# Twelve of 24 weight tiles are split in the first group of the main loop instead of in the front

## The edit

The front now splits 12 tiles (0 to 3 of the first attention, and the eight of ff_w1): one in each group, and four after them, as before. The other 12 (4 to 7 of the first attention, all eight of the second) are split in group 0 of the main loop: SyncE loads the raw tile into a buffer that is free then (a half of the second x buffer or of hat), ScalarE writes the high part right into the ring place at the end of slot s for tile s + 5, GpSimd the low part, TensorE waits for the split in place of the load, and SyncE stores the tile from the ring for the later groups.

```diff
+        IN_FRONT = [0, 1, 2, 3] + list(range(2 * HP, CUTS))
-        SHARE = [2, 2, 3, 3, 3, 3, 2, 2]
+        SHARE = [1] * G
-        LATE = range(sum(SHARE), CUTS)
+        LATE = range(sum(SHARE), len(IN_FRONT))
...
+        FRESH = [4, 5, 6, 7] + list(range(2 * HP, 3 * HP))
...
+                    if n - NR in FRESH:
+                        p = fresh_at(n - NR)
+                        sp.wait_ge(tile_stored[p % CR], 16 * (p // CR + 1))
+                    if n in FRESH:
+                        dst = fresh_raw(n).rearrange("p (w k n) -> p w k n", w=2, k=DK)
+                        if n == FRESH[0]:
+                            sp.wait_ge(raw_lo, len(pieces))
+                        elif n == 2 * HP:
+                            sp.wait_ge(z_started, 1)
+                        elif n == 2 * HP + 1:
+                            sp.wait_ge(lane_turned, 3)
+                        for w, cols in enumerate(raw_sources(i)):
+                            sp.dma_start(dst[:, w], cols).then_inc(rawt_loaded[fresh_at(n) % RT], 16)
...
+                def store_fresh(n):
+                    p = fresh_at(n)
+                    sp.wait_ge(tile_cut, p + 1)
+                    sp.dma_start(cut_tiles[tile_of(n)], as_f32(tile_flat[n % NR])).then_inc(tile_stored[p % CR], 16)
...
+                def fresh_lo(n):                      # GpSimd
+                    p, (hi, lo) = fresh_at(n), fresh_parts(n)
+                    pool.wait_ge(tile_cut, p)
+                    pool.wait_ge(cut_hi, p + 1)
+                    lo_of(pool, lo, fresh_raw(n), hi, tile_cut)
...
                 def slots(g):
                     x2_apply(g)
+                    if g == 0:
+                        fresh_lo(FRESH[0])
...
                     add_bias(z[:, :, :], hat[:, :, :], BO1).then_inc(z_started, 1)
+                    if g == 0:
+                        for n in FRESH[1:HP // 2]:
+                            fresh_lo(n)
                     for q in range(2):
                         power(lane_slice(q))
                         pool.wait_ge(lane_normed, 4 * g + q + 1)
                         zl = z[:, BT * q:BT * (q + 1), :]
                         add_bias(zl, zl, BO2).then_inc(bo2_added, 1)
+                        if g == 0 and q == 0:
+                            for n in FRESH[HP // 2:]:
+                                fresh_lo(n)
...
+                def fresh_hi(n):                      # ScalarE
+                    p, (hi, lo) = fresh_at(n), fresh_parts(n)
+                    act.wait_ge(rawt_loaded[p % RT], 32 * (p // RT + 1))
+                    act.activation(hi, fresh_raw(n), ACT.Copy).then_inc(cut_hi, 1)
...
                     o_hi(g, s)
+                    if g == 0 and s + 5 in FRESH and s + 5 > FRESH[0]:
+                        fresh_hi(s + 5)
...
                 def tile_in(n):                       # TensorE
-                    pe.wait_ge(tile_loaded[n % NR], 16 * (n // NR + 1))
+                    if n in FRESH:
+                        pe.wait_ge(tile_cut, fresh_at(n) + 1)
+                    else:
+                        pe.wait_ge(tile_loaded[n % NR], 16 * loads_until(n))
...
-                def attention_normed(q):
+                def attention_normed(g, q):
+                    if g == 0 and q in (1, 2):
+                        dve.wait_ge(tile_cut, fresh_at(FRESH[-2] if q == 1 else FRESH[-1]) + 1)
                     apply_to(lane_tiles(lane_of(q)), of(z), of(hat), lane_normed)
```

More of the change, by code:

```diff
@@ L325, in load_raw @@
                 dst = raw_tile[i % RT].rearrange("p (w k n) -> p w k n", w=2, k=DK)
-                for w, cols in enumerate(raw_sources(i)):
+                for w, cols in enumerate(raw_sources(IN_FRONT[i])):
                     sp.dma_start(dst[:, w], cols).then_inc(rawt_loaded[i % RT], 16)
@@ L330, in store_cut @@
                 sp.wait_ge(tile_cut, i + 1)
-                sp.dma_start(cut_tiles[i], as_f32(cut_flat[i % CR])).then_inc(tile_stored[i % CR], 16)
-                if i + RT < CUTS:
+                sp.dma_start(cut_tiles[IN_FRONT[i]], as_f32(cut_flat[i % CR])).then_inc(tile_stored[i % CR], 16)
+                if i + RT < len(IN_FRONT):
                     load_raw(i + RT)
@@ L382, in front_sp, with lo_of @@
                 load_piece(j)
+        def lo_of(pool, lo, rough, hi, done):
+            n = lo.shape[1]
+            for o in range(0, n, 256):
+                last = pool.tensor_tensor(lo[:, o:o + 256], rough[:, o:o + 256], as_f32(hi[:, o:o + 256]), ALU.subtract)
+            last.then_inc(done, 1)
         def front_pool(pool):
@@ L400, in power @@
                 pool.tensor_tensor(rstd[:, :], veps[:, :], minus_half[:, :], ALU.pow).then_inc(rstd_ready, 1)
[L402 to L406, removed]
             power(0)
@@ L415, in front_pool @@
                     hi, lo = cut_parts(i)
-                    lo_of(lo, raw_tile[i % RT], hi, tile_cut)
+                    lo_of(pool, lo, raw_tile[i % RT], hi, tile_cut)
                 if 2 <= g < EARLY + 2:
@@ L419, in front_pool @@
                     pool.wait_ge(raw_hi, j + 1)
-                    lo_of(pieces[j][2], staged[j], pieces[j][1], raw_lo)
+                    lo_of(pool, pieces[j][2], staged[j], pieces[j][1], raw_lo)
         def front_act(act):
@@ L436, in piece_hi @@
                     for r in range(NR, CR):
-                        act.wait_ge(tile_stored[r], 16 * (CUTS // CR))
+                        act.wait_ge(tile_stored[r], 16 * (len(IN_FRONT) // CR))
                 act.activation(pieces[j][1], staged[j], ACT.Copy).then_inc(raw_hi, 1)
@@ L723, in build, with fresh_at, loads_until, fresh_raw @@
         PER = SL + UNITS
+        FRESH = [4, 5, 6, 7] + list(range(2 * HP, 3 * HP))
+        def fresh_at(n):
+            return len(IN_FRONT) + FRESH.index(n)
+        def loads_until(n):
+            return sum(m not in FRESH for m in range(n % NR, n + 1, NR))
+        def fresh_raw(n):
+            half = 1 - n % 2
+            return flat_tiles(xgs[1] if n < HP else hat)[:, half * 2 * DK * P:(half + 1) * 2 * DK * P]
+        def fresh_parts(n):
+            return tile_flat[n % NR][:, 0:2 * DK * P], tile_flat[n % NR][:, 2 * DK * P:4 * DK * P]
         PASSES = ((0, 0), (0, 1), (1, 0))
@@ L886, in load_tile, with tile_of @@
                             sp.wait_ge(unit_done, UNITS * h + m - SL + 1)
-                    i = (r // (2 * HP)) * HP + r % HP if r < SL else 2 * HP + (r - SL) % NF
-                    sp.dma_start(as_f32(tile_flat[n % NR]), cut_tiles[i]).then_inc(tile_loaded[n % NR], 16)
+                    i = tile_of(r)
+                    if n - NR in FRESH:
[12 more added lines that the diff above has]
+                    else:
+                        sp.dma_start(as_f32(tile_flat[n % NR]), cut_tiles[i]).then_inc(tile_loaded[n % NR], 16)
+                def tile_of(r):
+                    return (r // (2 * HP)) * HP + r % HP if r < SL else 2 * HP + (r - SL) % NF
+                def store_fresh(n):
+                    p = fresh_at(n)
+                    sp.wait_ge(tile_cut, p + 1)
+                    sp.dma_start(cut_tiles[tile_of(n)], as_f32(tile_flat[n % NR])).then_inc(tile_stored[p % CR], 16)
                 def load_ctx(g):
@@ L905, in _ @@
                 for r in range(CR):
-                    sp.wait_ge(tile_stored[r], 16 * (CUTS // CR))
+                    sp.wait_ge(tile_stored[r], 16 * (len(IN_FRONT) // CR))
                 for g in range(G):
@@ L924, in _ @@
                         load_tile(PER * g + r)
+                        if g == 0 and r - 1 in FRESH:
+                            store_fresh(r - 1)
                 store_x3(G - 1)
@@ L1148, in begin @@
                     save_qk(g, 2)
+                    if g == 0:
+                        fresh_hi(FRESH[0])
                 def feed_forward(g, more):
@@ L1585, in turn_step @@
                     elif j == 2:
-                        attention_normed(q)
+                        attention_normed(g, q)
                     elif j == 3:
@@ L1765, in feed_forward @@
                     step(8)
-                    attention_normed(3)
+                    attention_normed(g, 3)
                     gated_lo(g, 4)
```

## What the kernel has to compute

```python
x = x + _L0_xcond_ref(cond, layernorm(x), ctx, W, U)        # tanh, a softmax over the batches
x = x + _L0_ffn_ref(layernorm(x), Win, bin_, W1, b1, W2, b2, Wout, bout)

def _L1_xcond_ref(x, t, context, ...):
    h1 = adaln(x, t, norm1_w, norm1_b)
    x = mha(h1, h1, attn1_wq, attn1_wk, attn1_wv, attn1_wo, attn1_bo) + x      # 16 heads of 64
    h2 = adaln(x, t, norm2_w, norm2_b)
    x = mha(h2, context, attn2_wq, attn2_wk, attn2_wv, attn2_wo, attn2_bo) + x
    h3 = adaln(x, t, norm3_w, norm3_b)
    return glu_ff(h3, ff_w1, ff_b1, ff_w2, ff_b2) + x

x = x + _L1_ffn_ref(layernorm(x), router_w, wg, wu, wd)     # 8 experts, top 2, capacity 640
```

## Where the time went without the edit

| what | before |
|---|---|
| time, median of 3 runs | 2520.0 us (2519.92 to 2521.08) |
| the profiled execution: time, span | 2521.47 us, 2519.7 us |
| TensorE matmul busy | 2364.1 us (94%) |
| VectorE, ScalarE, GpSimd busy | 1782.8, 1501.8, 512.7 us |
| mean granted TensorE clock | 0.965 |
| stretch 50 to 100 us: TensorE busy, DMA share, GB/s | 41.36 us, 0.99, 330 |
| stretch 100 to 150 us: TensorE busy, granted clock, DMA share | 33.28 us, 0.70, 0.49 |
| stretch 250 to 300 us: TensorE busy, granted clock, DMA share | 50.00 us, 1.00, 0.27 |
| GpSimd, low parts of the front's tiles (128x256) | 40 instructions, 31.5 us, 813 ns each |
| ScalarE, high parts of the front's tiles (128x512) | 24 instructions, 14.4 us; idle before them 14.2 us, 12.2 of it for the loads of wk |

### One profiled run, no edit

How to read it: one execution, slowest core, us unless ns; L and a number is a source line. 1 busy time by engine, 2 the same in 40 slices (tenths; PEclk the granted TensorE clock), 3 DMA queues, 4 the chain that set the end, 5 groups by cost and what they waited for, 6 DMA issues and landing times. The chain is left out here.

```text
span 2519.7 us, 50783 instructions
## 1 busy us (share of the span) xinstructions
PE 2364.1 (94%) x19574; PEld 2110.6 (84%) x19574; DVE 1782.8 (71%) x4776; ACT 1501.8 (60%) x4487; POOL 512.7 (20%) x475
## 2 busy tenths in 40 slices
PE   8879999999999999999999999999999932999997
PEld 6668888889888988898898889888988831899997
DVE  5578787677777777777787777777777667454552
ACT  3466676676667666766666676667666510444442
POOL 5420111012001200110121012001200101556653
PEclk9879999999999999999999999999999965999999
DMA  8833244235322632343244225322522411234331
GB/s 279 288 100 108 85 137 153 81 93 161 125 85 85 183 111 85 110 142 125 78 150 143 85 85 169 125 83 86 176 94 92 135 67 48 88 97 118 93 78 22
DMA packets 128956, 292.78 MB, mean 116 GB/s; under 512 B 15351, under 2 KB 69835, under 8 KB 128715
## 3 DMA queue, kind: packets, MB, share of 16 engines
q1 hardware_dynamic: 121036, 278.89, 35.1%
q0 software_dynamic: 7680, 10.65, 2.4%
HBM read 263.13 MB, written 26.38 MB: 115 GB/s over the span
## 5 line engine op out<-in xcount | busy, mean ns | idle before, releaser
L1078 ACT ACTIVATE arena<-bank,nmx 128x256 f32<-128x256 f32 x1024 | 481.1, 486 | 30.4 <-DVE nmx L1531 27.3
L1084 ACT ACTIVATE arena<-bank 128x512 f32<-128x512 f32 x464 | 254.9, 597 | 282.5 <-PE bank L1311 280.8
L1281 PE MATMUL bank<-parts 128*128 128x256 f32 x3072 | 410.8, 284 | 2.5 <-DVE parts L1526 2.5
L1281 PEld LDWEIGHTS bank<-parts 128*128 128x128 f32 x3072 | 386.3, 192 | 3.9 <-DVE parts L1526 2.9
L1531 DVE TENSOR_REDUCE nmx<-bank 128x2 f32<-128x512 f32 x512 | 330.0, 679 | 28.6 <-PE bank L1302 26.9
L1540 DVE TENSOR_SCALAR arena<-arena,rrec 128x256 f32<-128x256 f32 x1024 | 324.6, 359 | 17.9
L937 POOL TENSOR_SCALAR veps<-aggr 128x2 f32<-128x2 f32 (+1 forms) x56 | 13.4, 240 | 1342.6 <-DVE aggr L1497 1120.3
L1319 PE MATMUL bank<-arena 128*64 128x256 f32 x2048 | 277.5, 392 | 8.5 <-ACT arena L1089 4.7
L1311 PE MATMUL bank<-ident,arena 128*128 128x128 f32 x2048 | 279.3, 279 | 1.6 <-DVE arena L1540 1.6
L1302 PEld LDWEIGHTS bank<-parts 64*128 64x128 f32 x3072 | 197.1, 185 | 92.0 <-issue 85.2
L1536 DVE RECIPROCAL rrec<-rsum 128x2 f32<-128x2 f32 x512 | 84.6, 165 | 249.5 <-ACT arena L1078 248.6
(11 more groups left out here) (295 smaller groups left out, 3630.7 us busy)
## 6 DMA issues: line engine op xcount, KB each, us to landing
parts<-cut_tiles SPq DMA_DIRECT2D x384, 512.0 KB, 3.5
cut_tiles<-parts SPq DMA_DIRECT2D x24, 512.0 KB, 6.4
attn<-in_L_ffn_wd_dram SPq DMA_DIRECT2D x8, 1024.0 KB, 5.7
attn<-in_L_ffn_wg_dram SPq DMA_DIRECT2D x7, 1024.0 KB, 5.1
attn<-in_L_ffn_wu_dram SPq DMA_DIRECT2D x7, 1024.0 KB, 8.5
xg<-in_x_dram SPq DMA_DIRECT2D x12, 512.0 KB, 6.4
ctx_nat<-in_ctx_dram SPq DMA_DIRECT2D x12, 512.0 KB, 4.8
out_dram<-z SPq DMA_DIRECT2D x8, 512.0 KB, 5.2
```

The lines of the kernel that those rows point to most:

```text
L1078: last = act.activation(probs[N % 2][u][:, t, :], bank[u][:, t * S:(t + 1) * S], ACT.Exp, bias=nmx[:, u, t:t + 1], accum_out=rsum[:, u, t: ...
L1084: act.activation(pT[u][:, :, :], bank[2 + u][:, :].rearrange("p (k q) -> p k q", k=BT), ACT.Copy).then_inc(pT_saved, 1)
L1281: last = pe.matmul(b[:, w * S:(w + 1) * S], tile[i][:, w, k, :], src[j][:, k, cols], start=(k == 0 and n == 0), stop=(k == DK - 1 and n == 2))
```

## Timing with the edit

About level: a run takes 0.32% less time than it did.

The kernel after takes 2512.5 us (median of 9 runs, 2511.7 to 2516.8), the kernel before 2521.1 us (median of 9 runs beside them, 2518.9 to 2522.7). The ratio is 0.9968, 95% interval 0.9958 to 0.9977: the change makes the kernel faster by 0.32%, 8.6 us between the medians. The profiled executions are 9.8 us apart: spans of 2519.7 and 2509.9 us; that of the kernel after is the fastest of its nine runs, so the traces show a little more than the medians do.

What follows compares the result with a forecast made beforehand. It took TensorE's front waits, for ScalarE's late tanh and the last small load, as the bound: 7.8 us gained less 2.5 lost gave 5.3, taken as 6 for other shortened waits: 2514.0 us, range 2508.5 to 2519.0.

Steps and rivals of the forecast that it cites:

- waits that nobody had counted: Fewer front loads were expected to shorten other waits too, so the gain was taken as 6 us instead of 5.3.
- TensorE is held when ScalarE sits in a high part that waits for its raw load: Front's groups: late tanh idles TensorE 1.40 and 2.79 us; 4.2 us would go, perhaps 1.7 us of slow matmuls.
- The last small load, which SyncE issued behind the tile stores: Behind the front's groups, TensorE waits 3.73 us for it before the sums; 2.7 us were counted as gained.
- VectorE's shifts then set the start of the sums: Before the softmax sums: the reason only 2.7 of the 3.73 us of waiting were counted as gained.
- the front's gain: Everything after the softmax sums would move up by 6.9 us surely, up to 8.6 us; 7.8 taken midway.
- 4.2 us of gaps: TensorE's idle 1.40 and 2.79 us in the front's groups, expected to go with one tile a group.
- slow matmuls: Front group after the longer gap: 16 matmuls took 5.38 us, not 3.69; perhaps 1.7 us to gain.
- A high part behind the copy that ends a slot costs nothing: Group 0: twelve high parts of 0.63 us fall where ScalarE idles 1.02 us anyway; nothing added on the path.
- In slot 18 VectorE needs a power that GpSimd computes only after the last tile's low part: 3 us, 2 of them on TensorE: Group 0, slot 18: VectorE stands about 3 us for the power; 2 us of loss charged to TensorE.
- Small collisions of GpSimd with VectorE: Added work in group 0 of the main loop was expected to cost 0.5 us through such collisions.
- The strongest way to the other side: Low parts hitting VectorE's normalisation and stores delaying loads: about 1 us in each of twelve slots, 2525 us; slower 0.10.

## Looking back

### Why the prediction was right, and which term was off

The kernel was forecast at 2514.0 us, in 2508.5 to 2519.0, faster; it took 2512.5 us. Time, range and sign held, the time in part by luck: the forecast started from 2520.0 us, the median of three runs, where nine runs gave 2521.1, and its gain of 6 us was 8.6 between the medians and 9.8 in the traces. Its terms added up to 5.3 us (7.8 gained in the front, 2.5 lost in the main loop), and 0.7 more were taken for waits that nobody had counted; measured in the traces are 11.4 gained and 1.6 lost. The terms, one by one:

- **The main cause is DMA traffic in the front, with SyncE's time to issue it.** "The front" is the part ahead of the main loop, which goes through eight groups of batches and where all 24 weight tiles were split into a high part (ScalarE) and a low part (GpSimd) and stored. From 36 to 100 us the DMA engines were busy for a share of 1.00, at 330 GB/s; the change takes 9.4 MB out of the front (12 raw tiles of 256 KB and 12 stores of 512 KB), the share falls to 0.80, and the main loop's first product starts 11.4 us earlier (148.33 to 136.92). Making twelve of the stores in the front tiny, in a kernel that still makes all 24 high and low parts there and issues as many DMA transfers, gave 7.0 of the 11.6 us that lie between that kernel and the kernel after (2524.0, 2517.0 and 2512.5 us). This shows the bytes of the stores as the larger part, whether they delay the loads in the DMA engines or SyncE's issues (which took 35.7 instead of 47.0 us there). Adding 18 stores of 512 KB to the kernel after, with no other work on ScalarE or GpSimd, took 10.9 us back (2523.4 us), by bytes and by SyncE's issues together: of TensorE's 7.7 us of waiting there, 3.6 passed before SyncE issued the load. The other 4.6 us of the 11.6 are the raw loads of those tiles, SyncE's issues of them and the parts on ScalarE and GpSimd together; no run tells these apart.
- **"TensorE is held when ScalarE sits in a high part that waits for its raw load" was right as the way it showed, and short as the cause.** The forecast said that with one tile a group the loads lie far ahead. They do, and ScalarE's 14.2 us of waiting went to zero. But the program order was only a part: with twelve stores made tiny and the same order of ScalarE's program its waiting fell to 7.8 us. So about half of it was loads that came late behind the stores; for the other half the old order and the raw loads are left.
- **"The last small load, which SyncE issued behind the tile stores" was right.** SyncE issued it at 90.91 us before and at 77.97 after, and TensorE's 3.7 us of waiting went to zero. That VectorE's shifts then set the start of the sums fits too: 0.87 us on TensorE for ScalarE's attn, and ScalarE's own waits there, 1.4 us in all, are for VectorE.
- **Mis-sized: the front's gain.** It was put at 6.9 to 8.6 us and measured 11.4. From the fourth to the eighth group 4.2 us of gaps and 1.7 us of slow matmuls were counted, 5.9 together; measured 6.7. Up to the start of the sums 2.7 us were counted; measured 3.5 (7.15 to 10.67 us earlier). And two items were not counted: 0.5 us before the fourth group, no more than two executions with the same front differ by (45.51 and 45.92 us), so not shown to come from the change; and 0.8 us in the sums, which took 14.35 us instead of 15.17 with the same 64 matmuls. The granted clock was 0.67 in the 6.7 us before the sums of the kernel before, in which TensorE was busy for 2.29 us, and 0.92 during them; after, it was 1.00 throughout.
- **"A high part behind the copy that ends a slot costs nothing" held.** (A slot is one of the 32 attention steps of a group in the main loop.) ScalarE's next copy still waits 0.98 us for TensorE.
- **"In slot 18 VectorE needs a power that GpSimd computes only after the last tile's low part: 3 us, 2 of them on TensorE" held.** VectorE waited 2.71 us and TensorE 2.46. With the power (the reciprocal root that a normalisation needs) moved ahead of that low part the kernel takes 2509.0 us, and the wait is gone.
- **Small collisions of GpSimd with VectorE were put at 0.5 us lost; at the first slot they turned into 1.5 us won.** Before, VectorE's scaling of the first probabilities stood still during GpSimd's addition of a bias, and TensorE waited 1.55 us for it; after, that addition starts later, behind the low part of the first tile split there. In the kernel that splits the twelve tiles in both places, with the front as before, the first slot is 1.6 us shorter too. The rows are in the last section.
- **The two halves together.** With the twelve tiles split in both places, the main loop's half alone made the kernel 2.8 us slower (ratio to before 1.0002 to 1.0021); 2.5 us were forecast for it. The strongest way to the other side, a loss of 1 us in each of twelve slots, did not come: 3.1 us were lost in the main loop behind the first slot, 2.5 of them in slot 18.

### What to carry to other kernels

When the DMA share of a stretch is 1.00, a wait for a load names who pays, not what is owed: look at what else the DMA engines move in that stretch, and take out what can be moved to one where they are less busy (here shares of 0.27 to 0.37 before). Look also at when the load was issued: what waits behind other issues in SyncE's program is late before it is a transfer. Putting the same bytes back as stores that nobody reads is a cheap way to tell both from the program order of ScalarE, and making stores tiny while they stay issued is one to tell the bytes from the issues. And when work goes into an engine's queue ahead of a tiny step that another engine waits for, put the tiny step first: here that alone was worth 2.7 us in the trace and 3.5 us between the medians.

### What the runs showed of the hardware

**VectorE's tensor_scalar stood still during a GpSimd addition.** Two of VectorE's scalings of 128x256 take 0.62 us. In the kernel before one pair took 2.72 us, and ended 0.15 us after GpSimd's addition of 2.39 us did (timeline of before):

```profile
153.23 5.06 POOL L978 TENSOR_SCALAR hat<-xg,x_aggr,x_rstd 128x256 f32<-128x256 f32 x4
...
156.73 0.62 DVE L1540 TENSOR_SCALAR arena<-arena,rrec 128x256 f32<-128x256 f32 x2
...
158.19 2.72 DVE L1540 TENSOR_SCALAR arena<-arena,rrec 128x256 f32<-128x256 f32 x2
158.37 2.39 POOL L948 TENSOR_TENSOR z<-hat,bias_bc 128x1024 f32<-128x1024 f32 x1
```

After, it is the first pair of the next softmax that meets the addition, in its middle, and takes 1.80 us:

```profile
147.04 0.62 DVE L1606 TENSOR_SCALAR arena<-arena,rrec 128x256 f32<-128x256 f32 x2
...
149.97 2.36 POOL L988 TENSOR_TENSOR z<-hat,bias_bc 128x1024 f32<-128x1024 f32 x1
...
150.95 1.80 DVE L1606 TENSOR_SCALAR arena<-arena,rrec 128x256 f32<-128x256 f32 x2
```

No run here isolates this, but in both places VectorE ends 0.15 and 0.42 us after GpSimd's addition. It is not so of every GpSimd instruction: four tensor_scalar of GpSimd ran from 153.23 to 158.29 us, over the pair at 156.73, which still took 0.62 us. The Trainium skill's page "SBUF — State Buffer", section "Who interferes with whom", says that a VectorE instruction in a two-port mode, which tensor_scalar can enter, and GpSimd take a shared pair of ports in turn, each for a whole instruction. The rows with the addition agree with it; the pair at 156.73, under GpSimd's tensor_scalar, shows no such block. The low parts come as two instructions of 0.7 us each, shorter than the addition of 2.4 us; that they are the smaller risk for it is argued and not tested.

**With the DMA engines full, most loads landed later, and SyncE spent longer on its issues.** In the stretch of 36 to 100 us the three 512 KB loads of ctx into ctx_nat landed a median 6.4 us after their issue before (DMA share 1.00), 4.5 us after (0.80), and 7.7 us with the extra stores (1.00). The 128 KB loads of raw ff_w1 tiles took 3.5 us in the kernel after and 5.9 us in it with the extra stores. But in the kernel before, with the share at 1.00 too, they took 3.6 us, while those of wk took 6.4: the share of the whole stretch alone does not give the time of a load. The 64 KB small load that TensorE waits for held it for 3.7 us before, for none after, and for 7.7 us with the extra stores. To issue a 128 KB load of wk took SyncE 0.73 us (mean of ten) in the kernel that splits the tiles in both places, and 0.52 us in the same kernel with twelve of the stores made tiny (share 0.85); a load of wq took 0.47 and 0.53 us. SyncE's 73 or 74 issues from 36 us to the last small load took 47.0 us in the first and 35.7 in the second, in which a tiny store took 0.34 us instead of 0.72.
